# Window attention in units of two images by four 8x8 squares, with one pair's norms and MLP inside the other pair's units

## The edit

The partitions now hold two images in two halves of 16 rows each, and the free axis is made of two pairs of images of 512 columns each (the load of x, the operands and the stores follow). A unit is 8 rows by 16 columns of each half of the two images of one pair, so four windows of each of two images. The shifted block then needs only the tokens of its own pair. The shift by 4 rows is made when the first block's MLP is contracted: the first 4 rows of a half come from the other partitions by an extra product and an identity product with the tokens. All 16 units of the two blocks are one loop. In each group of 4 units the norm, the MLP and (after the first block) the next block's norm of the other pair are placed inside the units; those of the last pair are placed at steps 11 to 22 of the non-local loop. The first 10 maximum products of the non-local stage are issued inside the last unit. Its maxima use two PSUM banks up to step 26 and three from there on, where they used three throughout. The matmuls that only kept the clock up between the stages go away. The split of tokens into high and low parts moves from VectorE to GpSimd, the copies for the first image go away, each operand row is loaded by two DMAs of half the size in place of one, and GpSimd's queue issues the left operand of the third image. The diff, cut to its core, follows; in loops that are wholly new only the added lines are shown.

```diff
+        folded = ps[:, 2:4, :].rearrange("p b t -> p (b t)")[:, PART:PART + HALF]
+        folded_last = ps[:, 1, :]
 
         def contract(pe, blk, h):
             pe.wait_ge(s_gelu[h], 2 * blk + 2)
-            for first in range(2):
+            first = SHIFT * SIDE if blk == 0 else 0
+            rest = OWN - PART if blk == 0 else PART
+            for turn in range(2):
                 for i in range(QUAD):
-                    for part in range(2):
-                        f = (first + part) % 2
-                        g = C * ((i + f) % QUAD)
-                        mm = nc.tensor.matmul(folded(blk, h)[C * i:C * i + C, part], v(f"r2{blk}")[g:g + C, C * f:C * f + C],
-                                              ge[g:g + C, h, f, part * (HALF // 2):(part + 1) * (HALF // 2)],
-                                              start=(first == 0), stop=(first == 1))
-                if first == 0:
-                    mm.then_inc(s_half[h], 1)
-                    pe.wait_ge(s_half[h], blk + 1)
+                    q = slice(C * i, C * i + C)
+                    second(blk, h, i, turn, folded[q, 0:PART], first, PART, turn == 0, turn == 1)
+                    mm = second(blk, h, i, 1 - turn, folded[q, PART:PART + rest], first + PART, rest, turn == 0, turn == 1)
+                if turn == 0 or blk == 0:
+                    between_halves(pe, mm)
+            if blk == 0:
+
+                for i in range(QUAD):
+                    q, o = slice(C * i, C * i + C), (i + 2) % QUAD
+                    r = slice(C * o, C * o + C)
+                    second(0, h, o, 0, folded[q, OWN:HALF], 0, HALF - OWN, True, False)
+                    mm = nc.tensor.matmul(folded[q, OWN:HALF], ident[r, r], xa[r, h * HALF:h * HALF + HALF - OWN],
+                                          start=False, stop=False)
+                between_halves(pe, mm)
+                for i in range(QUAD):
+                    mm = second(0, h, (i + 2) % QUAD, 1, folded[C * i:C * i + C, OWN:HALF], 0, HALF - OWN, False, True)
...
+        def pair_of(u):
+            return u % UNITS0 // PAIR
+
+        def lower_strip(u):
+
+            return (u // 2 % 2 == 1) != (u >= TOTAL - PAIR)
+
+        def top_row(u):
+
+            return SIDE // 2 * pair_of(u) + WS * lower_strip(u)
+
...
+        def turn(u):
+
+            return u % PAIR if u >= PAIR else None
+
...
+            for u in range(TOTAL - 1):
+                k = turn(u)
+                pair, blk = pair_of(u - 4), block_of(u - 4)
+                more = blk == 0
+                early = k == 3 and more
+
+                def second_norm():
+                    pe.wait_ge(a_mxx, u + 1)
+                    pe.wait_ge(a_res, u - 1)
+                    centred_pairs(pe, 2 + 2 * blk, pair, (xa, xb)[blk])
+
+                def next_unit():
+                    values(u + 1)
+                    queries_keys(u + 1, True)
+
+                if k == 1:
+                    exp_scores(u, first=second_norm, third=lambda: variances_pairs(pe, 2 + 2 * blk, pair))
+                    pe.wait_ge(s_ln[pair], 2 * blk + 3)
+                elif k == 2:
+                    exp_scores(u, third=lambda: contract(pe, blk, pair))
+                    pe.wait_ge(s_mres[pair], blk + 1)
+                elif early:
+                    pe.wait_ge(s_ln[pair], 4)
+                    exp_scores(u, middle=next_unit)
                 else:
+                    exp_scores(u)
+
+                max_scores(u + 1, 0)
+                max_scores(u + 1, 1)
+                if k == 0:
+                    denominators(u - 1)
+                    pe.wait_ge(a_qx, u + 2)
+                    project(u - 2)
+                    values(u + 1)
+                    queries_keys(u + 2, True)
+                elif early:
+                    denominators(u - 1)
+                    max_scores(u + 1, 2)
+                    sums(u)
+                    queries_keys(u + 2, False)
+                    max_scores(u + 1, 3)
                 else:
...
+                    values(u + 1)
+                    if u + 2 < TOTAL and k != 2:
+                        queries_keys(u + 2, True)
+                    if u == 1:
+                        pe.wait_ge(s_late, 16)
+                    if u > 0:
+                        denominators(u - 1)
+                if k == 2 and more:
+                    pe.wait_ge(a_exp, 4 * u + 4)
+                    centred(pe, 3, pair, xb)
+                if not early:
+                    max_scores(u + 1, 2)
+                    max_scores(u + 1, 3)
+                    if u == 0:
+                        pe.wait_ge(s_fold, FOLDED)
+                    sums(u)
+                if k == 0:
+                    project(u - 1)
+                elif k == 1:
+                    pe.wait_ge(a_red, 4 * u + 8)
+                    expand(pe, blk, pair)
+                elif u >= 2:
+                    if k == 2 and more:
+                        variances(pe, 3, pair)
+                    project(u - 2)
+
+            last(exp_scores, denominators, sums, project)
+
...
+            for u in range(TOTAL):
+                k = turn(u)
+                pair, blk = pair_of(u - 4), block_of(u - 4)
+                more = blk == 0
+                next_early = k == 3 and more
+                n = 2 + 2 * blk
+
+                if k == 1:
+                    squares_pairs(act, n, pair)
+                if next_early:
+                    queries(u + 1)
+                    keys(u + 1)
                 for i in range(IMGS):
+                    if i == 2 and k == 1:
+                        logs_pairs(act, n, pair)
+                    if i == 2 and next_early:
+                        max_queries(u + 1)
+                    exps(u, i)
+                if next_early:
+                    values(u + 1, True)
+                if k == 1:
+                    reciprocals(act, n, pair)
+                if u > 0:
+                    sums_logs(u - 1)
+                    if k == 0:
+                        invert_sums(u - 1)
+                if u + 2 < TOTAL and k != 2:
+                    queries(u + 2)
+                    keys(u + 2)
+                if u > 0 and k != 0:
+                    invert_sums(u - 1)
+                if u + 1 < TOTAL and not next_early:
+                    values(u + 1)
+                if u + 2 < TOTAL and k != 2:
+                    max_queries(u + 2)
+                if k == 1:
                     table(GELU)
+                if k == 2 and more:
+                    squares(act, 3, pair)
+                sums_copy(u)
+                if k == 1:
                     for f in range(2):
+                        gelu(act, blk, pair, f)
                     table(EXP_AND_LN)
+                if k == 2 and more:
+                    deviations(act, 3, pair)
+                if u == UNITS0 - 2:
+                    bias_high(act, 1)
+                    act.wait_ge(s_late, 16)
+                    nc.scalar.activation(cls[:], const("cls"), ACT.Copy)
+                    nc.scalar.activation(off[:], const("off").rearrange("p (t n) -> p t n", t=3), ACT.Copy)
...
+            for u in range(TOTAL - 1):
+                k = turn(u)
+                pair, blk = pair_of(u - 4), block_of(u - 4)
+                if k == 1:
+                    residual(dve, u - 2)
+                elif k != 2 and u >= 3:
+                    residual(dve, u - 3)
+                if k == 3 and blk == 0:
+                    normalised(dve, 3, pair, xb, xa)
+                    first_keys(u + 1)
+                spread(u + 1)
+                if k == 2:
+                    mlp_residual(dve, blk, pair)
+                for at in range(4):
+                    if k == 0 and at == 1:
+                        residual(dve, u - 2)
+                    if k == 1 and at == 3:
+                        normalised(dve, 2 + 2 * blk, pair, (xa, xb)[blk], hn)
+                    maxima(u + 1, at)
+                max_spread(u + 1)
+                if u == 0:
+                    ahead(1)
+                if u == UNITS0 - 2:
+                    bias_low(dve, 1)
+
...
+            for u in range(TOTAL):
+                k = turn(u)
+                if k == 3 and UNITS0 - 1 <= u < TOTAL - 1:
+                    stage(u + 1)
+                    stage(u + 2)
+                    normalise(u - 2)
+                    spread(u + 1)
+                    stage(u + 3)
+                    spread(u + 2)
+                elif k == 2:
+                    normalise(u - 2)
+                elif k == 1:
+                    if u + 2 < TOTAL:
+                        spread(u + 2)
                 else:
+                    if u >= 2:
+                        normalise(u - 2)
+                    if u + 3 < TOTAL:
+                        stage(u + 3)
+                    if k == 0:
+                        normalise(u - 1)
+                    if u + 2 < TOTAL:
+                        spread(u + 2)
+                after(pool, a_kb, done["spread"])
```

(255 more changed lines are left out.)

691 lines of the change are left out of this document (216 added, 475 removed).

## The computation

```python
def _block(x, H, W, shift, mask, ...):
    shortcut = x
    h = layernorm(x, n1g, n1b).reshape(B, H, W, Cc)
    if shift > 0:
        h = jnp.roll(h, (-shift, -shift), (1, 2))
    # 8x8 windows, 8 heads of 4 channels
    qkv = (xw @ qw + qb) ...
    attn = einsum('bhnd,bhmd->bhnm', q * SCALE, k) + bias (+ mask)
    o = softmax(attn) @ v @ pw + pb
    # windows back, rolled back if shift > 0
    x = shortcut + o
    h2 = layernorm(x, n2g, n2b)
    return x + (gelu(h2 @ f1w + f1b) @ f2w + f2b)

# after both blocks, xf = (b, c, n) with n = 1024
g_x = einsum('bcn,oc->bno', xf, Wg) + bg
f = einsum('bnc,bcm->bnm', xf.T, xf)
y = einsum('bnm,bmo->bno', softmax(f), g_x)
out = einsum('oi,bihw->bohw', Wz, y) + bz + x
```

## The kernel as it stood

| what | before |
|---|---|
| time, median of 3 runs | 257.19 us (257.07 to 259.33) |
| span of the profiled execution, slowest core | 256.0 us (cores 252.4 to 256.0) |
| PE busy | 223.3 us (87%) |
| ScalarE busy | 172.4 us (67%) |
| VectorE busy | 159.1 us (62%) |
| GpSimd busy | 103.7 us (41%) |
| chain that ended last | PE 80%, VectorE 6%, ScalarE 5%, issue 4% |

### One profiled run, no edit

How to read it: one execution, slowest core, us unless ns; L and a number is a source line. 1 busy time by engine, 2 the same in 40 slices (tenths; PEclk the granted TensorE clock), 3 DMA queues, 4 the chain that set the end, 5 groups by cost and what they waited for, 6 DMA issues and landing times.

```text
span 256.0 us, 8309 instructions; the slowest of 8 cores (252.4 to 256.0 us)
## 1 busy us (share of the span) xinstructions
PE 223.3 (87%) x3316; PEld 129.7 (51%) x3316; DVE 159.1 (62%) x317; ACT 172.4 (67%) x420; POOL 103.7 (41%) x141
## 2 busy tenths in 40 slices
PE   3978999999899778879999889967889999999881
PEld 2446566566553445356656454334466555655320
DVE  3148788788645276465867674355399878787312
ACT  2464689777789668547978767944435777877970
POOL 4423486868477140517998846310000001111120
PEclk9999999999999968979999999995999999999999
DMA  6528000000006000000003300011055501100000
GB/s 173 147 56 208 26 5 3 4 3 0 4 3 164 5 3 3 0 3 1 4 3 84 86 4 3 3 42 41 14 123 124 131 7 24 22 18 16 21 13 21
DMA packets 7622, 10.30 MB, mean 40 GB/s; under 512 B 1920, under 2 KB 4128, under 8 KB 7584
## 3 DMA queue, kind: packets, MB, share of 16 engines
q1 hardware_dynamic: 7136, 8.98, 14.6%
q10 hardware_dynamic: 448, 0.79, 1.0%
HBM read 2.80 MB, written 0.52 MB: 13 GB/s over the span
## 4 chain that ended last, share of the span: by engine, by line
PE 80%; DVE 6%; ACT 5%; issue 4%; DMA 1%; POOL 1%; DVEq 0%; ACTq 0%; POOLq 0%
PE ps L1202 13%; PE ps L601 7%; PE ps L576 7%; PE ps L586 6%; PE ps L1256 6%; PE ps L614 5%; PE ps L597 4%; PE ps L620 3%; PE ps L387 3%; PE ps L630 3%; PE ps L461 2%; PE ps L445 2%; PE ps L550 2%; DVE mneg L873 2%; PE ps L559 2%
## 5 line engine op out<-in xcount | busy, mean ns | idle before, releaser
L961 POOL TENSOR_TENSOR kbx<-k,cst 64x1024 fp32r<-64x1024 f32 x30 | 57.5, 1917 | 37.2 <-ACT k L735 34.9
L873 DVE TENSOR_REDUCE mneg<-ps 128x8 f32<-128x512 f32 x64 | 41.5, 686 | 19.3 <-PE ps L576 19.1
L1308 DVE TENSOR_REDUCE m<-ps 128x1 f32<-128x512 f32 x64 | 40.1, 676 | 9.8 <-PE ps L1202 9.7
L1202 PE MATMUL ps<-rop,lop 127*128 127x512 f32 (+1 forms) x128 | 41.5, 438 | 2.3 <-DVE rop L1209 1.4
L749 ACT ACTIVATE ex<-ps 128x512 f32<-128x512 f32 x64 | 33.5, 600 | 14.1 <-PE ps L601 14.1
L1383 ACT ACTIVATE ex<-ps 128x512 f32<-128x512 f32 x64 | 34.7, 603 | 5.6 <-PE ps L1202 5.4
L1397 POOL TENSOR_TENSOR tmp<-nd,rcp 128x128 f32<-128x128 f32 x7 | 3.2, 460 | 71.8 <-DVE rcp L1324 71.8
L1202 PEld LDWEIGHTS ps<-rop,lop 127*128 127x128 f32 (+1 forms) x128 | 22.3, 193 | 13.8 <-DVE m L1308 3.9
L576 PE MATMUL ps<-kbx,qm 128*128 128x512 f32 x64 | 26.5, 487 | 2.3 <-DVE mneg L873 1.4
L865 DVE SCALAR_TENSOR_TENSOR qx<-ps,folds,cst 128x512 f32<-128x512 f32 x32 | 22.4, 743 | 1.9 <-ACT k L735 1.9
L601 PE MATMUL ps<-bst,keyhot 128*128 128x512 f32 x64 | 20.5, 430 | 0.0
(11 more groups left out here) (133 smaller groups left out, 335.3 us busy)
## 6 DMA issues: line engine op xcount, KB each, us to landing
kbx<-byr SPq DMA_DIRECT2D x4, 256.0 KB, 3.6
kbx<-bmq SPq DMA_DIRECT2D x4, 256.0 KB, 4.3
kbx<-bmq SPq DMA_DIRECT2D x8, 128.0 KB, 3.0
lop<-hi SPq DMA_DIRECT2D x6, 128.0 KB, 2.3
rop<-hi SPq DMA_DIRECT2D x6, 128.0 KB, 2.4
xa<-x_dram ACTq DMA_DIRECT2D x2, 256.0 KB, 4.8
byk<-biases_dram SPq DMA_DIRECT2D x4, 128.0 KB, 6.0
xq<-xb SPq DMA_DIRECT2D x32, 16.0 KB, 1.8
```

What stands on the lines that cost most here:

```text
L873: nc.vector.tensor_reduce(mneg[:, b, NH * t:NH * t + NH], ps[:, 2 + at % 2, :].rearrange("p (h m) -> p h m", h=NH), AX_X, ALU.max, negate= ...
L961: nc.gpsimd.tensor_tensor(pairs(kbx, b, a)[r], k32[r, b].unsqueeze(2).broadcast_to([64, 2, NH, WTOK]), head8[r].unsqueeze(1).unsqueeze(3). ...
L1202: return nc.tensor.matmul(out, lhs[:, i, nb * P:(nb + 1) * P], rhs[:, i, h * HALF:(h + 1) * HALF], start=True, stop=True)
L1308: nc.vector.tensor_reduce(m16[:, i % 2, nb, half:half + 1], ps[:, m % 3, :], AX_X, ALU.max).then_inc(n_red, 1)
```

## Forecast, written ahead of the run

TensorE was taken to bound the attention; from 257.2 us, 7 less in attention, 11 less before the first non-local score product and 6 more within that loop gave 245 us, range 237 to 252 us.

## On the chip

New time over old: 1.0961, so slower.

| | before | changed |
|---|---|---|
| time, median of 4 runs | 257.46 us (257.07 to 259.33) | 283.09 us (281.99 to 285.35) |
| ratio, 95% interval | | 1.0961 (1.0888 to 1.1034) |
| span of the profiled execution, slowest core | 256.0 us | 283.6 us (its own time 285.35 us) |
| start to the fifth attention unit | 54.87 us | 56.20 us |
| fifth to sixteenth unit | 107.74 us | 114.60 us |

The change made the kernel 9.6% slower. The three stretches account for the 27.6 us between the spans: 1.3 us at the start, 6.9 us in the attention and 19.4 us from the sixteenth unit on. The 1.3 us can't be read further: kernels that share this stretch took 54.8 to 57.7 us for it. Core 4 is the slowest by 4.1 us; the other seven cores take 276.0 to 279.5 us, and before they took 252.4 to 254.9 us.

The account below looks back on a forecast made before the run.

Parts of the forecast that it names:

- a possible wait for the third image's operands: Non-local loop: one of four costs that together give back 5 to 6 us; no size of its own.
- three other costs: Non-local loop: the last MLP, two table loads and the two-bank maxima, within the 5 to 6 us given back.
- the sum: Whole kernel: 257.2 - 7 - 11 + 6 = 245 us, from attention, time before the first score product, and non-local loop.
- 11 less ahead of the first score product: From the sixteenth unit's start to the first non-local score product: about 18 us against some 29 before.
- the attention was to give back 7 us: Fifth to sixteenth unit: 32 us extra beyond plain units before, 25 us by estimate after the change.
- the boundary between the blocks: Eighth and ninth attention units before the change: 36.1 us against 13.7 for two plain units, so 22.4 us extra.
- plain units: Attention units taken as the baseline for extra time: 6.87 us each, with PE busy for 6.49.
- 9 to 10 us per group of four units: Attention, early group: 3.4 us norm and expansion, some 3 contraction and next norm, 3 to 4 next pair's first windows.
- The way to the other side: Attention groups cost 13 us each, first non-local product waits for GpSimd's split: 259 us; slower by over 1% had 0.05.

Follow-up runs that it names:

- the relieved queue: Changed kernel with one DMA per operand row (first half of tokens), GpSimd's queue issuing the first image's left operand and 16 token copies: 262.4 us, ratio 1.0142.

## Looking back

### Why the prediction was wrong

**What made the kernel slower is SyncE's queue in the non-local stage.** TensorE waited there 19.4 us for DMAs: 6.4 us for the first image's operands, 1.6 us for the third's, 11.4 us for one row of shifts. Each issue occupies the queue for 0.63 us, the change doubled the operand DMAs of an image from 6 to 12, and it put 28 issues and a store in front of that row. With half the operand DMAs (the same bytes, but both halves of an image's operands from its first half of tokens) and with 19 issues moved to GpSimd's queue, and the rest of the change in place, the kernel took 262.4 us and not 283.1 us. That is 20.7 of the 25.6 us of the slowdown, or, against the kernel before in the same session, from 1.096 down to 1.014. From the sixteenth unit on the slowest core took 89.5 and not 112.8 us: 15.2 us less idle time of TensorE and 8.1 us less busy time, at a clock of 0.94 and not 0.83. The second part is large only on this core, whose clock had fallen most; core 0's span went from 277.4 to 258.0 us.

**The step that failed first: "a possible wait for the third image's operands" and three other costs were to give back 5 to 6 us within the non-local loop.** That wait was 1.6 us. But the price of issuing was not counted at all: neither for the first image (the sum let the products start with the sixteenth unit's data) nor for small transfers that stand ahead of an urgent one. SyncE's issues are no engine's busy time in the profile; they show in the waits of its queue and in the queue's timeline, which the prediction left out of account.

**The rest of that step came out near by luck.** With the relieved queue the stretch from the sixteenth unit to the end took 89.5 us against 93.4 us before, 3.9 us less; the sum had 11 less ahead of the first score product and 6 more behind it, so 5 less. The first exponential of the stage, which follows that product at once, splits the stretch (ScalarE's line of it, with the times of the first and the last of 64, before and then with the relieved queue):

```profile
L1383 ACT ACTIVATE ex<-ps x64: 589/599/629, 195.0 to 247.9; 128x512 f32<-128x512 f32 x64
L1469 ACT ACTIVATE ex<-ps x64: 570/598/630, 198.3 to 253.0; 128x512 f32<-128x512 f32 x64
```

It came 32.4 us after the sixteenth unit's start before and 26.7 us now, so 5.7 us less and not 11, and the rest took 62.8 against 61.0 us, so 1.8 more and not 6. The prediction put the first score product at some 29 us before, which the trace has at about 32, and at 18 after the change. The last norm's first product alone came 17 us after the unit's start, and its last ended at 24 us; 2.6 us of this is the wait that is left.

**The second step that failed: the attention was to give back 7 us; it took 6.9 us more.** I read the boundary between the blocks as 22.4 us beyond two plain units, to be replaced by 9 to 10 us per group of four units. But TensorE was busy for 29.5 of those 36.1 us, and two plain units are 13.0 us of it, so 16.5 of the 22.4 us were busy time. 4.1 us of these were the matmuls that kept the clock up, which could go; the rest is work of the norms and the MLP, which moves with them. So over the eleven units 15.8 us could be won, 11.7 us idle and these 4.1, and eleven plain units have 4.2 us idle anyway. In their place came 3.0 us of contraction products, 1.7 us for the shift by 4 rows and 1.3 us of an MLP that before lay behind the sixteenth unit's start, and 7.6 us of idle time, which makes 19.2 us idle in all. TensorE's products of that stretch with the idle time before them, the changed kernel first, then before:

```profile
L634 PE MATMUL ps<-kbx,qm 128*128 128x512 f32 x44 | 17.2, 460 | 6.4 <-ACT qm L801 3.8 <-DVE xb L506 1.2 <-DVE mneg L943 0.7
L606 PE MATMUL ps<-wv,hs 128*128 128x128 f32 x22 | 4.7, 293 | 3.8 <-POOL hs L1004 1.8 <-DVE xa L911 1.4 <-DVE xb L911 0.7
L440 PE MATMUL ps<-ge,wts 32*32 32x256 f32 (+1 forms) x128 | 5.7, 333 | 1.8 <-ACT ge L433 0.9
```

```profile
L576 PE MATMUL ps<-kbx,qm 128*128 128x512 f32 x44 | 17.9, 478 | 1.6 <-DVE mneg L873 1.4 <-ACT lnv L373 0.2
L550 PE MATMUL ps<-wv,hs 128*128 128x128 f32 x22 | 4.6, 290 | 1.2 <-issue 1.1
L461 PE MATMUL ps<-ge,wts 32*32 32x256 f32 x64 | 2.7, 386 | 1.3 <-DVE mxx L882 1.0
L387 PE MATMUL ps<-cst 128*128 128x128 f32 x18 | 4.1, 390 | 0.0
```

The new idle time is mostly ahead of the next unit's score and value products, that is, where a unit has to start from fresh tokens. A group of four had to cost 9 to 10 us beyond plain units; the early ones cost 16.9 and 14.4 us (44.4 and 41.9 us against 27.5), and the last three units 7.7 us where I had 6. The largest miss is a group's fourth unit, where the next pair starts from its fresh norm: 3 to 4 us in the sum, 6.8 us in the first group and 4.1 in the second. The first unit of a group, for which I counted nothing, takes 1.6 to 1.9 us more, and the third 5.0 where I had 3. With the identity in place of the GELU and without its table loads nothing changed, and with the second block's windows taken ahead of its norm one unit lost 1.6 us and another gained 1.5 at a lower clock. So which of the waits in a group sets its length was not settled; for one fourth unit the rows point to GpSimd's 1.9 us of key spreading.

**The clock** has no term of its own in the sum. In the attention the granted clock rose, from 0.95 to 0.99, although the matmuls that kept it up were gone. Right behind the 6.4 and the 11.4 us without a product it was 0.50, which is 1.2 GHz (from 179.4 to 183.0 us and from 247 to 251 us). The Trainium skill, "TensorE: Matmul & The Clock Gate", Part 1, has the clock halved after idle time; behind these two waits the trace agrees. The slowest core's clock fell once more, to 0.62 from 189 to 207 us, while the other seven, with nearly the same waits, had 1.00; eight products of the last norm took 1.70 us there and 1.06 us on core 0. Why it fell on that core is open. It is part of the 6.2 us between core 0's 277.4 us and this core's 283.6 us.

**The way to the other side** was described as groups of 13 us each and a first product that waits for the split of the tokens, with 259 us. The early groups did cost more than 13 us, and the first product did wait, for the queue rather than the split; but with the rows of shifts left out the price was far too low.

### What to carry to other kernels

Count the DMA issues per queue like an engine's busy time, before and after a change: number times the issue time, in program order, against the moment at which each is needed. Put no batch of small, patient transfers ahead of a small urgent one, and look at every urgent one behind the batch, since moving only the first lets the wait reappear at the next. When overheads are to be spread over other work, subtract the bottleneck engine's work from the stretch first; only its idle time and work that goes away can be won, and each handoff may add some of it back.

### What the runs showed of the hardware

An issue on SyncE's queue took 0.59 us whether the DMA carried 128, 64 or 16 KB, with 0.04 us between; now and then one took 1.1 to 2.2 us. On GpSimd's queue three took 0.75, 0.55 and 0.53 us, so there it costs the engine about the same. Halving the number at equal bytes written shortened the wait for the first operands from 6.4 to 3.4 us. The larger DMAs can take longer to land: the one for which the first product waited, 128 KB, landed 4.9 us after its issue began when two queues issued the operands, against 2.0 us for 64 KB in the changed kernel. The Trainium skill, "DMA: Bandwidth & Descriptors", section "Anatomy of one DMA — SWDGE (gpsimd) path", puts the sequencer's dispatch on GpSimd's path at some 50 ns. An issue as a whole took 0.53 to 0.75 us on that queue here; how much of it is dispatch no run shows.
